# A four-layer block on 8 cores: output projection of pairs 0 to 6 in fp16 halves, key and first-query roots moved to ScalarE

**Trace summary.** How to read it: one execution, slowest core, us unless ns; L and a number is a source line. 1 busy time by engine, 2 the same in 40 slices (tenths; PEclk the granted TensorE clock), 3 DMA queues, 4 the chain that set the end, 5 groups by cost and what they waited for, 6 DMA issues and landing times.

```text
span 372.6 us, 9306 instructions; the slowest of 8 cores (362.1 to 372.6 us)
## 1 busy us (share of the span) xinstructions
PE 317.4 (85%) x3310; PEld 255.6 (69%) x3310; DVE 300.5 (81%) x933; ACT 242.1 (65%) x636; POOL 146.9 (39%) x208
## 2 busy tenths in 40 slices
PE   2479979697879999978978799999888977999893
PEld 1156646343858999968867489999767864888682
DVE  0286999978689999997385889999984677999964
ACT  3246554334379999997214699999985034799950
POOL 3182449146653222100165645555200347465201
PEclk9857999899999999999999699999999987899999
DMA  4749991000704544473000032532621000000000
GB/s 127 220 109 299 329 328 58 0 5 3 258 14 157 172 162 157 127 234 106 4 0 0 6 81 75 168 105 73 182 76 58 0 2 1 17 16 7 19 2 28
DMA packets 18846, 35.24 MB, mean 95 GB/s; under 512 B 3920, under 2 KB 10576, under 8 KB 17776
## 3 DMA queue, kind: packets, MB, share of 16 engines
q1 hardware_dynamic: 18224, 29.39, 26.6%
q10 hardware_dynamic: 576, 5.24, 3.9%
HBM read 31.99 MB, written 0.34 MB: 87 GB/s over the span
## 4 chain that ended last, share of the span: by engine, by line
PE 31%; DVE 28%; ACT 16%; issue 10%; POOL 6%; DMA 6%; SPq 1%; DVEq 0%; POOLq 0%; ACTq 0%
ACT over L1273 7%; PE bank L812 6%; PE bank L978 5%; ACT over L1283 4%; DVE over L1766 4%; DMA over<-in_experts_dram 3%; DVE over L1776 3%; PE bank L966 3%; PE bank L967 3%; DMA qB<-qT 3%; PE bank L839 2%; PE bank L733 2%; DVE x L1511 2%; DVE over L1403 2%; POOL rstd L543 1%
## 5 line engine op out<-in xcount | busy, mean ns | idle before, releaser
L1273 ACT ACTIVATE over<-over,nmax 128x512 f32<-128x512 f32 (+3 forms) x160 | 91.3, 574 | 4.1 <-DVE nmax L1766 4.1
L1766 DVE CUSTOM_DVE_ANT_0 over<-bank,bias_space,sn 128x512 f32<-128x512 f32 (+3 forms) x160 | 86.4, 555 | 5.6 <-PE bank L967 4.5
L1776 DVE SCALAR_TENSOR_TENSOR over<-bank,over 128x512 f16<-128x512 f32 (+1 forms) x128 | 73.6, 582 | 11.0 <-ACT over L1283 10.6
L1283 ACT ACTIVATE over<-bank 128x512 f16<-128x512 f32 (+1 forms) x128 | 65.6, 519 | 13.4 <-PE bank L978 12.5
L978 PE MATMUL bank<-ident,over 128*128 128x128 f32 x416 | 66.8, 279 | 7.0 <-DVE over L1776 5.6
L978 PEld LDWEIGHTS bank<-ident,over 128*128 128x128 f32 x416 | 48.0, 143 | 16.8 <-ACT over L1273 8.5
L966 PE MATMUL bank<-kh,qT 128*128 128x512 f16 (+3 forms) x160 | 49.3, 318 | 4.2 <-DMA qB<-qT 2.0
L967 PE MATMUL bank<-kl,qB 65*128 65x512 f16 (+3 forms) x160 | 49.6, 318 | 0.0
L647 POOL TENSOR_TENSOR qs<-qn,qs 128x512 f16<-128x512 f32 (+1 forms) x21 | 20.9, 996 | 56.8 <-DVE qs L1708 56.8
L997 PE MATMUL bank<-vh,over 128*128 128x64 f16 x416 | 41.4, 193 | 0.5 <-DVE over L1776 0.5
L999 PE MATMUL bank<-vh,over 128*128 128x64 f16 x416 | 41.4, 193 | 0.0
(11 more groups left out here) (175 smaller groups left out, 734.8 us busy)
## 6 DMA issues: line engine op xcount, KB each, us to landing
bias_space<-bias_rows SPq DMA_DIRECT2D x16, 512.0 KB, 4.5
bias_space<-in_bias_dram SPq DMA_DIRECT2D x4, 1280.0 KB, 14.5
bias_space<-in_bias_dram ACTq DMA_DIRECT2D x4, 1280.0 KB, 6.6
over<-in_experts_dram SPq DMA_DIRECT2D x10, 384.0 KB, 7.1
over<-in_L_cond_Wq_dram SPq DMA_DIRECT2D x2, 1024.0 KB, 7.7
over<-in_L_cond_Wout_dram SPq DMA_DIRECT2D x2, 1024.0 KB, 8.3
qB<-qT SPq DMA_DIRECT2D x14, 128.0 KB, 2.8
wq<-in_L_cond_Wq_dram SPq DMA_DIRECT2D x1, 1024.0 KB, 9.5
```

The lines of the kernel that those rows point to most:

```text
L1273: nc.scalar.activation(w, w, ACT.Exp, bias=nmax[it.n % 2][:, t, h:h + 1], scale=-1.0, accum_out=rsum[it.n % 2][:, t, h:h + 1]).then_inc(ex ...
L1283: nc.scalar.activation(prh[h][:, at:at + n], psT[number % 2][:, 0:n], ACT.Copy, scale=PROB_SCALE).then_inc(prT_high, 1)
L1766: vec.tensor_tensor_reduce(pr[h][:, offs[t]:offs[t] + n], psS[number % 3][:, 0:n], bt, negd, sn[it.n % 2][:, t, h:h + 1], ALU.add, ALU.min ...
L1776: vec.scalar_tensor_tensor(prl[h][:, at:at + n], psT[number % 2][:, 0:n], PROB_SCALE, prh[h][:, at:at + n], ALU.mult, ALU.subtract).then_i ...
```

**Timings so far.**

| what | value |
| --- | --- |
| median of 3 runs | 374.76 us (371.92 to 379.08) |
| profiled execution, its own time | 374.36 us |
| its span on the slowest core | 372.6 us |
| spans of the 8 cores | 362.1 to 372.6 us |
| busy: PE, PEld, DVE, ACT, POOL | 85%, 69%, 81%, 65%, 39% |
| attention layers 0, 1, 2, from the first scores (PE) to the last product of the projection | about 104 to 192, 208 to 300, 314 to 367 us |
| one pair in layer 1 (`o_rows` at 235.40, 244.61 and 253.81 us) | 9.2 us |
| chain that ended last, by engine | PE 31%, DVE 28%, ACT 16%, issue 10%, POOL 6%, DMA 6% |

**Reference program.**

```python
def ln(x, g, eps=1e-05):
    mean = x.mean(axis=-1, keepdims=True)
    var = ((x - mean) ** 2).mean(axis=-1, keepdims=True)
    return (x - mean) * jax.lax.rsqrt(var + eps) * g

def l2norm(t):
    return t / jnp.maximum(jnp.linalg.norm(t, axis=-1, keepdims=True), 1e-12)

xn = ln(x, g_norm)
q = (xn @ Wq).reshape(b, n, HEADS, DIM_HEAD).transpose(0, 2, 1, 3)
k, v = split(xn @ Wkv)                     # one key and value head for all
k, v = concatenate([nk, k]), concatenate([nv, v])
q = l2norm(q) * q_scale                    # layers 1 and 2
k = l2norm(k) * k_scale
sim = jnp.einsum('bhid,bjd->bhij', q, k) * SCALE + attn_bias
attn = jax.nn.softmax(where(causal, neg, sim), axis=-1)
out = jnp.einsum('bhij,bjd->bhid', attn, v).transpose(0, 2, 1, 3).reshape(b, n, HEADS * DIM_HEAD)
return ln(out @ Wout, g_out)
...
x = x + moe(x); x = x + layer0(x); x = x + layer1(x); x = x + layer2(x)
```

**Change tried.**

1. In layers 0 and 1 the projection's product of pairs 0 to 6 becomes three fp16 products (high by high, high by low, low by high). GpSimd makes the halves: of both layers' weights during layer 0 (`halve_out_weights`, two calls in each body), of the turned heads per pair (`halve_heads`). Pair 7, and all of layer 2, stay float32. The room of `outT` shrinks to four slots, so ScalarE's `oT_copy` of pair n waits for the halves of pair n-2. The heads are scaled by 16, the weights of layers 0 and 1 by 64, and the epsilon of the output norm with them.
2. In layers 1 and 2 the roots of the keys and of pair 0's queries are taken together by ScalarE (Ln, then Exp), and refined by three VectorE operations; ScalarE makes the high half of the keys. Keys and values are multiplied ahead of pair 0's queries.
3. Pair 0's turned second head goes to another bank and is copied by VectorE, and its part of `qB` is copied by head. The values' halves, pair 1's sum in layer 1, and pair 1's high half and turn move behind the first masks or scores of pair 0.

```diff
+        outT_space = after.take(4 * S)
+        outT_slots = outT_space.rearrange("p (k n) -> p k n", k=4)
...
+                def halve_heads(it):
+                    if not it or it.n == PAIRS - 1:
+                        return
+                    pool.wait_ge(oT_copied, it.count(1, 1))
+                    number = (PAIRS - 1) * layer + it.n + 1
+                    nc.gpsimd.tensor_copy(o16[:, it.n, 0], outT(layer, it.n)).then_inc(oT_high, 1)
+                    pool.wait_ge(oT_high, number)
+                    nc.gpsimd.tensor_tensor(o16[:, it.n, 1], outT(layer, it.n), o16[:, it.n, 0], ALU.subtract).then_inc(oT_halved, 1)
+                def halve_out_weights(which, k):
+                    pool.wait_ge(out_weights_loaded[which], 32)
+                    w = wo[which][:, k, :]
+                    nc.gpsimd.tensor_scalar(w, w, WEIGHT_SCALE, None, ALU.mult).then_inc(wo_step, 1)
...
+                    if k == PAIRS - 1:
+                        return
+                    nc.gpsimd.tensor_copy(wo16[which][:, k, 0], w).then_inc(wo_step, 1)
...
+                    nc.gpsimd.tensor_tensor(wo16[which][:, k, 1], w, wo16[which][:, k, 0], ALU.subtract).then_inc(wo_halved, 1)
                 def raw_body(before2, before, it, after, after2):
                     q_low_half(after)
                     next_bias(after2)
+                    if it:
+                        for which in range(2):
+                            halve_out_weights(which, (it.n + PAIRS - 1) % PAIRS)
+                    if before2:
+                        halve_heads(before2.ahead(-1))
                 def body(before2, before, it, after, after2):
                     q_rsqrt_norm(before2)
                     q_norm(before2)
                     q_low_half(before2)
                     q_squares(before)
+                    if before2:
+                        halve_heads(before2.ahead(-3))
...
                 positions(layer, (raw_body, body, short_body)[layer])
+                if layer == 1:
+                    halve_heads(Item(1, 5))
+                    halve_heads(Item(1, 6))
...
                 for k in range(summed[layer][t], upto):
-                    pe.wait_ge(oT_copied, PAIRS * layer + k + 1)
-                    ins = pe.matmul(y_rows(t), outT[:, k, t * P:(t + 1) * P], wo[layer][:, k, :],
-                                    start=(k == 0), stop=(k == PAIRS - 1))
+                    if layer == 2 or k == PAIRS - 1:
+                        pe.wait_ge(oT_copied, PAIRS * layer + k + 1)
+                        ins = pe.matmul(y_rows(t), outT(layer, k)[:, tile], wo[layer][:, k, :],
+                                        start=(k == 0), stop=(k == PAIRS - 1))
+                        continue
+                    pe.wait_ge(oT_halved, (PAIRS - 1) * layer + k + 1)
+                    pe.wait_ge(wo_halved, 2 * (PAIRS - 1))
+                    for half, (o_half, w_half) in enumerate(((0, 0), (0, 1), (1, 0))):
+                        ins = pe.matmul(y_rows(t), o16[:, k, o_half, tile], wo16[layer][:, k, w_half, :],
+                                        start=(k == 0 and half == 0), stop=False)
...
+                def lead_roots(it):
+                    n = T + 2 * tiles
+                    act.wait_ge(k_bounded, layer)
+                    act.wait_ge(q_summed, it.count(1, 1, 1))
+                    nc.scalar.activation(lead[:, 1, 0:n], lead[:, 3, 0:n], ACT.Ln).then_inc(q_rsqrt, 1)
+                    act.wait_ge(q_rsqrt, it.count(2, 1, 1))
+                    nc.scalar.activation(lead[:, 2, 0:n], lead[:, 1, 0:n], ACT.Exp, bias=lift_bias[:],
+                                         scale=-0.5).then_inc(q_rsqrt, 1)
+                def high_keys():
+                    act.wait_ge(kn2_ready, layer)
+                    nc.scalar.copy(ks[:], kn2[:].unsqueeze(2).to_broadcast([P, T, 2, DH])).then_inc(ks_high, 1)
...
                 def oT_copy(it):
                     act.wait_ge(oT_done, it.count(1, 1))
-                    nc.scalar.activation(outT[:, it.n, 0:tiles * P].rearrange("p (t n) -> p t n", n=P),
+                    if layer < 2 and it.n < PAIRS - 1:
+                        await_(act, oT_halved, (PAIRS - 1) * layer + it.n - 1)
+                    nc.scalar.activation(outT(layer, it.n)[:, 0:tiles * P].rearrange("p (t n) -> p t n", n=P),
...
+            def refine_roots(it):
+                n = T + 2 * TILES[it.layer]
+                dve.wait_ge(q_rsqrt, it.count(2, 2, 1))
+                bounded, square, root, refined = (lead[:, which, 0:n] for which in (3, 4, 2, 5))
+                link(vec.tensor_tensor(square, root, root, ALU.mult))
+                link(vec.scalar_tensor_tensor(square, square, -0.5 / LIFT ** 2, bounded, ALU.mult, ALU.mult))
+                link(vec.scalar_tensor_tensor(refined, square, 1.5, root, ALU.add, ALU.mult))
...
                     null_part(before)
                     mask_tile(it, 0, 0)
+                    if second_pair(after):
+                        pair_sum(after)
                     mask_tile(it, 0, 1)
                     mask_tile(it, 0, 2)
+                    first_values(it)
...
                     mask_tile(it, 1, 0)
+                    if second_pair(after):
+                        q_high_half(after)
```

More of the change, by code:

```diff
@@ L8 @@
+import math
 from contextlib import ExitStack
@@ L52 @@
 NORM_SCALE = 32.0
+OUT_SCALE = 16.0
+LIFT = 2.0 ** 15
 N_BIAS = 4
@@ L148, in build @@
         nkn = sb("nkn", [P, DH])
-        kss = sb("kss", [P, 3, T])
+        lead = sb("lead", [P, 6, 3 * T])
         nss = sb("nss", [P, 4])
@@ L222, in build @@
             wo.append(after.take(PAIRS * D).rearrange("p (k n) -> p k n", k=PAIRS))
+        wo16 = [after.take((PAIRS - 1) * D).bitcast(F16).rearrange("p (k c n) -> p k c n", k=PAIRS - 1, c=2) for _ in range(2)]
+        o16 = after.take((PAIRS - 1) * S).bitcast(F16).rearrange("p (k c n) -> p k c n", k=PAIRS - 1, c=2)
         bank = [ctx.enter_context(nc.psum_tensor(f"bank{n}", [P, 512], F32)) for n in range(8)]
@@ L387, in turned, with outT @@
             return tiles if layer == 0 else tiles[:, :, ::-1]
+        def outT(layer, k):
+            if layer == 2:
+                return outT_own[:, k]
+            return outT_slots[:, 3 if k == PAIRS - 1 else k % 2]
         def out_tiles(layer, t=0):
@@ L594, in between @@
                 for kind, layer, t in RSQ:
-                    if (kind == "out" and layer == n - 1) or (kind == "ln" and layer == n):
+                    if kind == "out" and layer == n - 1:
+                        held = OUT_SCALE * (WEIGHT_SCALE if layer < 2 else 1.0)
+                        rsqrt(rsq(kind, layer, t), mv[:, t, 1:2], rtmp[:, t:t + 1], rstd[:, t:t + 1], eps=LN_EPS * held ** 2)
+                    elif kind == "ln" and layer == n:
                         rsqrt(rsq(kind, layer, t), mv[:, t, 1:2], rtmp[:, t:t + 1], rstd[:, t:t + 1])
@@ L612, in q_squares @@
                         nc.gpsimd.tensor_tensor(qsq[:, 0:tiles], qraw[:, 0:tiles], qraw[:, 0:tiles], ALU.mult).then_inc(q_squared, 1)
-                    elif it.n == 0:
-                        rsqrt(rsq("k", layer), kss[:, 0], kss[:, 1], kss[:, 2], 1.0, 1e-24)
                 def q_rsqrt_norm(it):
-                    if not it or not norm:
+                    if not it or not norm or it.n == 0:
                         return
@@ L927, in pair_turn @@
                         for t in range(tiles):
-                            ins = pe.transpose(psX16[:, (tiles * h + t) * P:(tiles * h + t + 1) * P],
-                                               qs[:, t, h, :, :].rearrange("p c d -> p (c d)"), ident16[:])
+                            o = second_head_turned[:, t * P:(t + 1) * P] if it.n == 0 and h else \
+                                psX16[:, (tiles * h + t) * P:(tiles * h + t + 1) * P]
+                            ins = pe.transpose(o, qs[:, t, h, :, :].rearrange("p c d -> p (c d)"), ident16[:])
                     ins.then_inc(qT_done, 1)
@@ L936, in null_scores @@
                     if it.n == 0:
+                        pe.wait_ge(qT_second, layer + 1)
                         pe.wait_ge(kT_by_act, layer + 1)
@@ L955, in score @@
                         if it.n == 0:
-                            pe.wait_ge(qB_first, layer + 1)
+                            pe.wait_ge(qB_first, 2 * layer + 1)
                         else:
@@ L960, in score @@
                             pe.wait_ge(qB_copied[it.n % 2], 16 * seen)
+                    if h == 1 and t == 0 and it.n == 0:
+                        pe.wait_ge(qB_first, 2 * layer + 2)
                     await_(pe, masked, number - 2)
@@ L1027, in last_sums, with second_pair @@
                         project(layer, t, PAIRS)
+                def second_pair(it):
+                    return it is not None and it.n == 1
                 def raw_body(before2, before, it, after, after2):
@@ L1068, in body @@
                     score(it, 1, 0)
-                    q_turn(after)
```

(83 more changed lines are left out.)

80 lines of the change are left out of this document (51 added, 29 removed).

**Outcome.** Slower: a run takes 8.9% more time than it did.

| | before | after |
| --- | --- | --- |
| median, us | 374.50 | 407.24 |
| range of the runs, us | 371.92 to 379.08 | 403.94 to 409.80 |
| profiled execution: time, span on the slowest core | 374.36, 372.6 | 409.80, 408.0 |
| PE, DVE, ACT, POOL busy | 85%, 81%, 65%, 39% | 82%, 74%, 60%, 47% |
| mean granted TensorE clock of the cores | 0.94 to 0.97 | 0.885 to 0.912 |

The ratio is 1.0894, 95% interval 1.0781 to 1.1008: slower by 33 us.

The account below looks back on a forecast made before the run. It took layer 1 to be bound by VectorE, held by a loop through GpSimd's wait for ScalarE's copy: 374.8 + 20 (loop) - 3 (layer tails) - 1.5 (layer starts) = 390 us, range 382 to 396.

Parts of the forecast that it names:

- The wait closes a loop: Layer 1: halves waiting for ScalarE's copy of pair n-5 delay the next root; about 14.2 us a pair, not 9.2.
- The other way that the prediction named: Layer 1: copies come early enough that GpSimd doesn't hold VectorE; ends at 367 us; faster by over 2% given 0.06.
- Four pairs are hit: Layer 1: the roots of pairs 4 to 7 stand behind such a wait, 4 x 5.0 = 20 us.
- The loop's length: Layer 1: about 14.2 us a pair in place of 9.2, over four pairs 20 us.
- The step through GpSimd: Layer 1: halves 2.2 us, then root and scaling; VectorE's high half starts 5.4 us after the copy's end, before 0.4.
- the step that took the rest of the loop: Layer 1: from VectorE's high half to the end of the next copy, 8.8 us of the 14.2 us loop.
- The start of layers 1 and 2 gains 1 to 2 us: Pair 0's root leaves GpSimd (1.67 us), against three refining steps and pair 1's later start; 1.5 us in the sum.
- The fp16 halves of the projection gain 1.5 us in each of two layer tails: Layer tails: three fp16 products take 0.33 us against 0.45 for float32, some 13 on the path; 3 us together.
- GpSimd has room for the weights' halves in layer 0: Layer 0: GpSimd can make the weights' halves there; the forecast sum has no term for them.
- the rival that more GpSimd work as such slows VectorE: Follow-up run's rival, layer 1: the halves' 1.8 us of GpSimd work costs the time, staying within 5 us of 407.

**Why the prediction missed its range, though its direction and main mechanism held.**

The main cause is a wait in GpSimd's program: it costs about 27 of the 33 us. The change put the fp16 halves of a pair's turned heads between the squares of one pair and the root of the next, behind a wait for ScalarE's output copy, which is the last operation of ScalarE's body. The forecast was 390 us (382 to 396), and the kernel took 407.24 us. The prediction's arguments, one by one:

**The wait closes a loop: right.** The argument was that the root of the next pair now hangs on the copy, the copy hangs on VectorE's position, and VectorE's position hangs on the scaled queries that follow the root. The trace has it link by link: in one turn on the slowest core GpSimd is idle for 7.46 us until the copy, then come halves, root and scaling, and VectorE is idle for 5.76 us until the scaled queries are there. Four such waits of VectorE make 22.5 us on core 3. The other way that the prediction named, that the copies come early enough and the kernel ends at 367 us, did not happen. With the halves one pair later in GpSimd's program, and all their work kept, layer 1 went from 88.3 to 61.3 us on core 3. With the wait alone put into the kernel before, and no halves, the kernel took 393.99 us (1.0465, interval 1.0359 to 1.057) and layer 1 80.7 us.

The PSUM page of the Trainium skill (PSUM — Partial Sum Buffer, section Engine vs sequencer instructions) says that "ScalarE/VectorE/GpSimdE queues are strict FIFO". The trace agrees: on the slowest core the sum that the root at 264.23 us takes was there at 256.29 us, and the root stood behind the wait.

**Four pairs are hit: right.** One period of 8.7 us, four of 15.2 to 16.6, then 8.2 and 7.7.

**The loop's length, 14.2 us a pair and 20 us in all: the term that was mis-sized.** Measured are 15.9 us on average, 6.7 us over the period of before, 27 us for the four. The step through GpSimd was right: VectorE's high half starts 5.2 us behind the copy's end, forecast 5.4 (the halves take 1.8 us, forecast 2.2). What failed is the step that took the rest of the loop, 8.8 us from VectorE's high half to the end of the next copy, from rows at full clock: it takes 10.7. With VectorE idle for 5.8 us of each turn, TensorE idles too, and then works at a low clock. In the 8 us behind one high half on core 3 the granted clock is 0.52 and 0.62, near the lower of its two levels of 1.2 and 2.4 GHz, and VectorE waits 1.85 us there for scores and null scores. Over the four turns these waits are 5.8 us, against 0.9 for scores in layer 1 before. On the slowest core TensorE's turn of the queries takes 1.06 us in each of the four, where it took 0.62. The kernel with the wait alone has a gap of the same kind: 12.1 us a pair by the durations, 13.7 measured, clock 0.89 over the layer, 4.4 us of such waits. That the lower clock makes up all of the 1.6 to 1.9 us is argued from these rows, and no run held the clock fixed.

The Trainium skill says on its page TensorE: Matmul & The Clock Gate, section What's actually happening, that the default state is throttled at 1.2 GHz and that activity releases it. On that the trace agrees: the granted clock is 1.00 over layer 1 in the kernel before and with the halves one pair later, and 0.86 with the loop.

**The start of layers 1 and 2 gains 1 to 2 us: wrong, and the second part of the miss.** The way from layer 0's last division to layer 1's first grew by 5.4 us, and that into layer 2 by 1.6. Pair 0's first score did come earlier, 25.3 us behind the last division against 26.3. But the change also lets pair 1 start behind pair 0's first masks; the prediction noted that and gave it too small a price. Pair 0 alone can't fill the engines: pair 1's turned queries are copied at 35.2 us against 29.7, its first mask comes at 41.2 against 35.8, and TensorE, busy for 7.2 us in place of 11.5 in the stretch from 28 to 40 us, has a clock of 0.57 there, against 0.85. Putting back only pair 1's sum moved the first exponential from 30.7 to 27.9 us and the first division by 0.7 us. With all of pair 1's steps put back, and the halves one pair later, the first division came at 46.5 us, and the time then equals that of before (1.0015, interval 0.997 to 1.006). So 2.9 of the 5.4 us go with pair 1's place on core 3, and 3.5 of 5.4 in the mean of the eight cores. What is left shows on core 3 with pair 1 back in place: pair 0's first mask comes 0.8 us later than before (27.7 us against 26.9), pair 1's first mask 2.4 us later (38.2 against 35.8), although its turned queries are copied only 0.5 us later (30.2 against 29.7), and the clock between is 0.63 in place of 0.85. Which part of the new lead-in does that was not isolated. Nor was the 1.6 us ahead of layer 2, where no run put pair 1 back; pair 1's turned queries are copied 2.4 us later there (27.8 us against 25.4 on core 3).

**The fp16 halves of the projection gain 1.5 us in each of two layer tails, 3 together: price right, gain not there.** A tail is the stretch behind a layer's last division. Three products take 0.35 us against 0.45, and in layer 0's tail TensorE is done 1.4 us sooner. But the tail is paced by VectorE, which takes the row tiles through output norm, residual and input norm: its last input norm there starts 14.1 us behind the last division in both kernels, and so it does in layer 1's tail. None of the forecast gain reaches the next layer. What was gained lies ahead of the last division, where some of the products stand between the last pairs: with the loop gone, layer 1 takes 60.9 us in place of 63.4 on core 3, but 61.0 in place of 62.2 on core 0. That the products alone do that was not isolated.

**GpSimd has room for the weights' halves in layer 0: right.** It is busy 42.6 us of the 62 from 125 to 187 us on the slowest core, and the layer is 0.6 us shorter than before on core 3. This also speaks against the rival that more GpSimd work as such slows VectorE.

The sum, on core 3: 24.9 us in layer 1 (the loop's 27, less the 2.4 by which the layer is shorter without it), 5.4 ahead of it, 1.6 ahead of layer 2, -0.6 in layer 0. These make 31.3 us, and the medians are 33 apart. Core 3's own spans differ by 29.4, as its first stage was 1.9 us shorter; the slowest core of after is core 0.

**What to carry to other kernels.**

Before putting slack work on an idle engine, look at what it waits for, not only at how long it takes: on an engine that works through its program in order, a wait that is released late in a period holds everything behind it, and if that feeds the next period, it closes a loop. Here one pair's delay in the program (27 us of 407, no work removed) decided it. And price such a loop above its durations at full clock: here TensorE's clock was 0.52 and 0.62 in the 8 us behind an idle stretch, and the loop took 15.9 us where the rows at full clock gave 14.2. Before counting a shorter product as a gain, look at who paces the stretch: TensorE was done 1.4 us sooner and the last norm started at the same time.

**What the runs showed that was not expected.**

A faster projection was followed by a slower start. After layer 0 the projection ends sooner, TensorE idles for longer ahead of the turns of the row tiles (2.8 us in two waits, against 1.7 in one), and in the 4 us from 12 to 16 us behind the last division the granted clock is 0.57 where it was 1.00 before (core 3 of after, then core 3 of before):

```profile
191.62:195.62 4.00, 3.93 (x22) 3.64 (x21) 1.70 (x5) 1.25 (x4) 1.59 (x3) 0.57 0.01 4
```

```profile
194.18:198.18 4.00, 3.64 (x32) 3.40 (x31) 1.70 (x5) 1.88 (x6) 1.60 (x3) 1.00 0.00 0
```

TensorE issues 22 instructions there in place of 32, while busy nearly all the time, and the key rows end 0.8 us later. The shorter projection gained nothing on the path, as VectorE's steps stand at the same distances, and the lower clock then cost time. On all eight cores this stretch has a clock of 0.57 to 0.67 after, and 1.00 before; that the longer idle time lowers it fits the rows, but no run tests it alone.
